# Two, two and two fewer matmuls on zeros ahead of the first GCN stage of an eight-core graph kernel

## The chip, the cores and the metric

The kernel runs on the eight cores of one Trainium2 chip: two dies, cores 0 to 3 and cores 4 to 7. Each core works on its own four graphs of a batch of 32 and talks to no other core. The metric is the device time of one execution in microseconds (us), taken on the slowest core; the figure of a kernel is the median over its runs. A core's span is the time from its first to its last instruction.

## The reference

`x` is (32, 256, 128): 32 graphs, 256 nodes, 128 features. `adj` is one 256 x 256 weighted adjacency for all graphs. Two blocks follow each other, each with a layer norm and a ReLU ahead of it and a residual around it. The first is a GCN of two layers and then four small LSTMs over windows of 1 to 4 nodes; the second is masked attention with four heads.

```python
h = max(layernorm(x), 0)
h = relu(einsum('ts,bsh->bth', adj, h @ Wg0 + bg0))
h = relu(einsum('ts,bsh->bth', adj, h @ Wg1 + bg1))
for p in range(1, 5):                    # windows of p nodes
    last = lstm_last(Wih[p-1], Whh[p-1], bih[p-1], bhh[p-1], windows(h, p))
    h = h.at[:, p-1::p, :].set(last)     # the last node of each window
x = x + h
h = max(layernorm(x), 0)
x = x + attention(h @ W, mask = adj == 0)
```

## The kernel before, in words

A core takes its four graphs as two streams (index s) of two graphs each (index b). Every engine has a list of stages written out by hand (`ORDER`, one list each for TensorE, ScalarE, VectorE, GpSimd and the store queue), and works through it strictly in that order; semaphores carry the data from engine to engine. In the profile the engines are PE (TensorE matmul), PEld (TensorE weight load), ACT (ScalarE), DVE (VectorE), POOL (GpSimd) and SP (the queue that issues most loads).

The loads come first. ACT issues the transposed adjacency `adjt` (256 KB, line 685). SP issues, in this order, the two graphs of stream 0 (`xn`, 128 KB each, line 413), the biases, the GCN weights, the two graphs of stream 1 (line 417), and then the LSTM weights and the rest.

The first layer norm of graph (s, b) goes through three engines. DVE takes the statistics (`LA` and `LG`, lines 788 and 794; `LV`, line 799) and subtracts the mean (`LB`, line 805); POOL raises the variance to the power -1/2 (`PW1`, line 458, result `rstd`); ACT applies scale and ReLU to the graph's two tiles (`LC`, line 702, two instructions, result `h_nat`).

TensorE's list begins with these stages, in this order:

- ahead of the list, `WARM_UP` matmuls on a tile of zeros (line 479); each is 128 rows by 512 columns in bf16, and nobody reads its result;
- `B0` (line 492): the row sums of `adjt`, four fp32 matmul instructions of 256 columns; ACT turns them into a bias (`B0c`, line 695), which needs the bias vector from POOL (`minus_bg`, line 454);
- `G1(0,0)` (line 516): `h_nat` of graph (0,0) times `adjt`, again four instructions of 256 columns. Ahead of it stand two further groups of zeros, `WARM_UP_STATS` matmuls (line 509) behind a wait for the statistics of the first graph and `WARM_UP_LATE` matmuls (line 512) behind a wait for its `rstd`; then comes the wait for `LC` of that graph;
- `C1` (line 500), which needs `B0c`; `G1(0,1)`; `G2(0,0)` (line 522, needs ACT's or DVE's copy `Z`, lines 707 and 810, of the G1 result); `G1(1,0)`; `G2(0,1)`; `G3(0,0)` (line 528, needs DVE's `H1`, line 816); `G2(1,0)`; `G3(0,1)`; and `G4(0)` (line 535), the second product with `adjt` for stream 0, which needs DVE's `Y1` (line 827).

From `G4(0)` on come ReLU (`H2`, line 713), the LSTM steps (lines 565 to 603), the second layer norm, and attention (scores line 648, transposes line 659, values line 679). DVE writes the residual (line 981) and SP stores four results (line 430). On DVE, the four statistics chains and the LSTM bias (`bias`, lines 776 to 780) stand ahead of `H1(0,0)`, `C1c` (line 821), `Z(1,0)`, `H1(0,1)`.

The lines that the change touches:

```python
WARM_UP, WARM_UP_STATS, WARM_UP_LATE = 12, 3, 4        # line 19
for _ in range(WARM_UP):                               # line 478
    mm(gate_ps[1][:, 1, :], warm[:, 0:P], warm[:], start=True, stop=True)
```

Of the kernel before, what the change touches and what calls it, by code (L numbers as in the profile page):

```python
# [15 lines left out]
MAX_SKIP = 4  # L16
BANK = 512
WORK_BANKS, GATE_BANKS = 4, 2
WARM_UP, WARM_UP_STATS, WARM_UP_LATE = 12, 3, 4
EPS = 1e-5  # L20
MASKED = 1e30
BIGGEST = 3e38
# [1010 lines left out]
```

How the kernel before makes its waits and increments, by code:

```python
        @block.sync  # L410
# [8 lines left out]
            for p in range(SPLIT_P):  # L419
                sp.dma_start(wih[:, p], wih_t[:, p]).then_inc(wih_in[p], 16)
            sp.dma_start(whh[:, 0:1], whh_t[:, 0:1]).then_inc(whh_in, 16)
            sp.dma_start(wih[:, SPLIT_P:], wih_t[:, SPLIT_P:]).then_inc(wih_rest_in, 16)
            sp.dma_start(whh[:, 1:], whh_t[:, 1:]).then_inc(whh_rest_in, 16)
            sp.dma_start(xt[:], x_t).then_inc(x_t_in, 16)
            sp.dma_start(wqkv[:], qkv_w).then_inc(qkv_w_in, 16)
            sp.dma_start(mask[:], adj_q).then_inc(adj_q_in, 16)
            for stage in ORDER["sync"]:
                name, s, b = stage
                sp.wait_ge(y_ready[s], ordinal("vector", ("OA", s, b)))
                sp.dma_start(out[:, s, b, :], y_t[:, s, b, :]).then_inc(stored, 16)
            sp.wait_ge(stored, STREAMS * SB * 16)
# [1 line left out]
        @block.gpsimd  # L434
        def _(pool):
            nc.gpsimd.memset(minus_half[:], -0.5).then_inc(zeroed, 1)
            nc.gpsimd.memset(ident[:], 0.0).then_inc(zeroed, 1)
            pool.wait_ge(zeroed, 2)
            nc.gpsimd.affine_select(out=ident[:], in_=ident[:], compare_op=ALU.not_equal, fill=1.0, base=0,
                                    pattern=[[-1, P]], channel_multiplier=1).then_inc(ident_ready, 1)
            nc.gpsimd.memset(ones[:], 1.0).then_inc(ones_ready, 1)
# [24 lines left out]
        @block.tensor  # L466
# [8 lines left out]
                return bank_of(use)  # L475
            pe.wait_ge(warm_ready, 1)
            for _ in range(WARM_UP):
```

## Time and profile before

| | |
|---|---|
| median of three runs | 92.01 us (91.93 to 92.21) |
| the profiled execution | 92.26 us |
| spans of its eight cores | 89.4 to 90.5 us |
| PE busy on the slowest core | 82.5 us, 91% of the span |
| DVE, ACT, POOL busy | 69.0, 64.0, 13.0 us |
| DMA | 4.47 MB, nearly all in the first fifth of the span |

The page shows the slowest core; each further view can be had for any core. The execution's time is 1.76 us above the longest span, which is what lies around the cores' own work. "PE busy" counts the matmuls with zeros too. The granted clock is a column of the profile, where 1.00 stands for the full 2.4 GHz and 0.50 for 1.2 GHz. The pace of the matmuls shows the same thing in another way, as the distance from one start to the next.

### The profile page before, as it was taken

How to read it: one execution, taken by the hardware profiler on the slowest of the kernel's cores; microseconds unless marked ns; L12 is line 12 of the kernel's file. 1: busy time of each engine (PE TensorE's matmuls, PEld its weight loads, DVE VectorE, ACT ScalarE, POOL GpSimd, SP SyncE). 2: the span in 40 equal slices, each digit the busy share in tenths (PEclk: the TensorE clock that was granted, in tenths of full speed). 3: DMA queues.
4: the chain of work that ended last, by engine and by line, in shares of the span. 5: the costliest groups of instructions: out<-in, count | busy, mean ns of one | idle time of the engine just before them, and what ended most of it. 6: DMA issues, size and time to landing. Idle time of an engine off the chain costs nothing.

```text
span 90.5 us, 2063 instructions; the slowest of 8 cores (89.4 to 90.5 us)
## 1 busy us (share of the span) xinstructions
PE 82.5 (91%) x625; PEld 69.2 (76%) x625; DVE 69.0 (76%) x279; ACT 64.0 (71%) x203; POOL 13.0 (14%) x25
## 2 busy tenths in 40 slices
PE   4999999999999899999999999969975998999950
PEld 1355898897999799999999999959554885865620
DVE  1098566368979976747989976897799999999980
ACT  4125440496999979696859967668299999999910
POOL 3045769300000000000050020050200000000000
PEclk9999999999999999999999999999999999999996
DMA  0989899500000000000000000000000000000032
GB/s 17 265 206 119 140 382 343 200 17 4 7 0 4 0 0 0 7 0 0 0 0 0 7 0 0 4 0 4 0 0 7 0 0 0 4 7 0 0 130 101
DMA packets 2890, 4.47 MB, mean 49 GB/s; under 512 B 448, under 2 KB 1856, under 8 KB 2880
## 3 DMA queue, kind: packets, MB, share of 16 engines
q1 hardware_dynamic: 2736, 4.08, 16.2%
q10 hardware_dynamic: 144, 0.26, 0.8%
q8 instruction: 5, 0.08, 0.4%
q14 instruction: 5, 0.04, 0.2%
HBM read 3.82 MB, written 0.52 MB: 48 GB/s over the span
## 4 chain that ended last, share of the span: by engine, by line
PE 77%; ACT 15%; DVE 4%; issue 2%; ACTq 0%; DVEq 0%
PE gate_ps L568 16%; PE gate_ps L603 12%; ACT probs L753 9%; PE gate_ps L565 7%; PE gate_ps L479 6%; ACT gate L723 4%; PE work_ps L535 4%; PE gate_ps L659 3%; PE work_ps L516 3%; PE work_ps L679 2%; PE gate_ps L679 2%; PE work_ps L659 2%; PE gate_ps L582 2%; PE gate_ps L627 2%; PE gate_ps L522 1%
## 5 line engine op out<-in xcount | busy, mean ns | idle before, releaser
L723 ACT ACTIVATE gate<-gate_ps,gate_bias 128x128 f32<-128x128 f32 (+2 forms) x78 | 26.4, 411 | 4.3 <-PE gate_ps L603 2.7
L753 ACT ACTIVATE probs<-probs,neg_max 128x256 f32<-128x256 f32 x32 | 15.8, 502 | 1.7 <-DVE neg_max L944 1.7
L568 PE MATMUL gate_ps<-h_t,wih 128*128 128x128 f32 (+1 forms) x104 | 16.8, 296 | 0.0
L568 PEld LDWEIGHTS gate_ps<-h_t,wih 128*128 128x128 f32 x104 | 14.4, 189 | 0.6 <-issue 0.2
L603 PE MATMUL gate_ps<-h_step,whh 128*128 128x128 f32 (+1 forms) x80 | 12.6, 291 | 0.0
L603 PEld LDWEIGHTS gate_ps<-h_step,whh 128*128 128x128 f32 x80 | 10.9, 190 | 0.2
L730 ACT ACTIVATE tanh_c<-cell 128x256 f32<-128x256 f32 (+2 forms) x22 | 7.9, 360 | 4.2 <-DVE cell L863 2.6
L464 POOL TENSOR_TENSOR rstd<-veps,minus_half 128x1 f32<-128x1 f32 (+1 forms) x6 | 3.5, 599 | 44.4 <-DVE veps L916 44.4
L479 PE MATMUL gate_ps<-warm 128*128 128x512 bf16 x12 | 5.3, 632 | 1.2 <-DVE warm L770 1.2
L753 ACT ACTIVATION_READ_ACCUMULATOR probs<-probs,neg_max 128x1 f32 x32 | 6.3, 196 | 0.0
L944 DVE CUSTOM_DVE_ANT_0 probs<-gate_ps,mask 128x256 f32<-128x256 f32 x16 | 6.0, 419 | 0.0
L944 DVE CUSTOM_DVE_ANT_0 probs<-work_ps,mask 128x256 f32<-128x256 f32 x16 | 6.0, 420 | 0.0
L858 DVE SCALAR_TENSOR_TENSOR cell<-gate 128x256 f32<-128x256 f32 (+2 forms) x10 | 3.8, 378 | 2.6 <-ACT gate L723 2.4
L648 PE MATMUL work_ps<-qk_t 32*128 32x256 f32 x32 | 4.6, 399 | 1.0 <-DVE neg_max L944 1.0
L648 PE MATMUL gate_ps<-qk_t 32*128 32x256 f32 x32 | 4.5, 398 | 0.9 <-DVE neg_max L944 0.5
L702 ACT ACTIVATE h_nat<-h_nat,rstd 128x128 f32<-128x128 f32 x8 | 2.7, 391 | 3.5 <-POOL rstd L458 3.5
L841 DVE SCALAR_TENSOR_TENSOR u<-gate 128x128 f32<-128x128 f32 (+2 forms) x12 | 3.9, 325 | 1.7 <-ACT gate L723 1.6
L659 PE MATMUL work_ps<-ident,probs 128*128 128x128 f32 x32 | 4.6, 277 | 0.1
L479 PEld LDWEIGHTS gate_ps<-warm 128*128 128x128 bf16 x12 | 1.6, 144 | 3.9 <-issue 2.8
L788 DVE BATCH_NORM_STATS2 stats<-xn 128x6 f32<-128x128 f32 x8 | 1.9, 284 | 3.5 <-DMA xn<-x_nat 3.5
L659 PE MATMUL gate_ps<-ident,probs 128*128 128x128 f32 x32 | 4.6, 276 | 0.0
L565 PE MATMUL gate_ps<-p_hi,w_hi 128*128 128x256 f32 x14 | 4.2, 309 | 0.3 <-ACT gate L723 0.3
(146 smaller groups left out, 194.1 us busy)
## 6 DMA issues: line engine op xcount, KB each, us to landing
xn<-x_nat SPq DMA_DIRECT2D x4, 128.0 KB, 4.5
wih<-wih_t SPq DMA_DIRECT2D x2, 256.0 KB, 5.8
wih<-wih_t SPq DMA_DIRECT2D x1, 512.0 KB, 9.0
whh<-whh_t SPq DMA_DIRECT2D x1, 512.0 KB, 11.1
xt<-x_t SPq DMA_DIRECT2D x1, 512.0 KB, 11.8
out<-y_t SPq DMA_DIRECT2D x4, 128.0 KB, 2.0
adjt<-adj_t ACTq DMA_DIRECT2D x1, 256.0 KB, 3.8
whh<-whh_t SPq DMA_DIRECT2D x1, 256.0 KB, 7.7
```

What stands on the lines that cost most here:

```text
L479: mm(gate_ps[1][:, 1, :], warm[:, 0:P], warm[:], start=True, stop=True)
L565: last = mm(gate_ps[s][:, part, at:at + n], w[:, p - 1, g, :], split_columns(s, i, lower), start=first and m == 0, stop=False, skip_group_ ...
L568: last = mm(gate_ps[s][:, part, at:at + n], wih[:, p - 1, g, :], window(s, i), start=first, stop=FIRST[i], skip_group_check=True)
L603: last = mm(gate_ps[s][:, part, at:at + n], w[:, g, :], src[:, s, 0:n], start=False, stop=fills_gates(stage), skip_group_check=True)
L648: last = mm(banks[head][:, qt * T:(qt + 1) * T], qk_t[rows, s, 0, b, qt * P:(qt + 1) * P], qk_t[rows, s, 1, b, :], start=True, stop=True, ...
L659: last = nc.tensor.transpose(dst[:, at:at + P], probs[:, s, stage[2], qt, kt * P:(kt + 1) * P], ident[:])
L723: nc.scalar.activation(gate[:, s, i % 2, g, 0:n], gate_ps[s][:, part, at:at + n], ACT.Tanh, bias=gate_bias[:, p - 1, g:g + 1], scale=(1.0 ...
L730: nc.scalar.activation(tanh_c[:, s, cell_slot(i), 0:n], cell[:, s, cell_slot(i), 0:n], ACT.Tanh, scale=0.5).then_inc(tanh_ready[s], 1)
L753: last = nc.scalar.activation(probs[:, s, stage[2], qt, :], probs[:, s, stage[2], qt, :], ACT.Exp, scale=-1.0, bias=neg_max[:, s, b, qt, h ...
L841: stt(out=u[:, s, 0:n], in0=gate[:, s, i % 2, GATE_I, 0:n], scalar=1.0, in1=gate[:, s, i % 2, GATE_G, 0:n], op0=ALU.add, op1=ALU.mult).the ...
L858: stt(out=now, in0=gate[:, s, i % 2, GATE_I, 0:n], scalar=1.0, in1=gate[:, s, i % 2, GATE_G, 0:n], op0=ALU.add, op1=ALU.mult).then_inc(c_r ...
L944: last = nc.vector.tensor_tensor_reduce(out=probs[:, s, stage[2], qt, :], in0=bank_of(use)[:, qt * T:(qt + 1) * T], in1=mask[:, qt, :], sc ...
```

## The change

Three constants. Two of the twelve matmuls on zeros at the start go, two of the three behind the wait for the statistics, and two of the four behind the wait for `rstd`. All waits stay, and so do all other instructions and their order on every engine.

```diff
-WARM_UP, WARM_UP_STATS, WARM_UP_LATE = 12, 3, 4
+WARM_UP, WARM_UP_STATS, WARM_UP_LATE = 10, 1, 2
```

## Rows read from the trace of the kernel before

**Rows 1.** All cores: span, mean granted TensorE clock.

```profile
core 1: 90.5 us, clock 0.992
core 2: 90.2 us, clock 1.000
core 3: 90.0 us, clock 0.999
...
core 6: 90.5 us, clock 0.992
core 7: 89.9 us, clock 1.000
```

**Rows 2.** Chain that ended last, core 1: start, us, engine, tile, line, count.

```profile
1.18 5.30 PE gate_ps L479 x12
6.48 1.23 PE work_ps L492 x4
7.71 0.65 PE gate_ps L509 x3
...
9.22 0.86 PE work_ps L516 x4
...
87.78 0.42 DVE y_t L981
```

**Rows 3.** Timeline, core 1, 5.5 to 14.5: start, us, instruction, [idle before <-releaser].

```profile
5.99 0.69 ACT L702 ACTIVATE h_nat<-h_nat,rstd 128x128 f32<-128x128 f32 x2 [3.35 <-POOL rstd L458]
...
9.02 0.70 POOL L458 TENSOR_TENSOR rstd<-veps,minus_half 128x2 f32<-128x2 f32 x1 [1.02 <-DVE veps L799]
9.06 1.03 PE L516 MATMUL work_ps<-adjt,h_nat 128*128 128x256 f32 x4
...
10.86 0.17 DVE L780 COPY gate_bias<-bias_sum 128x4 f32<-128x4 f32 x1
...
11.66 1.03 PE L516 MATMUL gate_ps<-adjt,h_nat 128*128 128x256 f32 x4
...
11.94 0.42 DVE L816 TENSOR_TENSOR h_t<-gate_ps,minus_bias 128x256 f32<-128x256 f32 x1 [0.92 <-PE gate_ps L522]
...
14.28 0.42 PE L535 MATMUL work_ps<-adjt,y_nat 128*128 128x256 f32 x1
```

**Rows 4.** The same view of core 3, 3.9 to 13.6.

```profile
6.43 0.49 DVE L788 BATCH_NORM_STATS2 stats<-xn 128x6 f32<-128x128 f32 x2 [1.09 <-DMA xn<-x_nat]
...
8.31 0.69 ACT L702 ACTIVATE h_nat<-h_nat,rstd 128x128 f32<-128x128 f32 x2 [0.83 <-POOL rstd L458]
...
9.15 1.10 PE L516 MATMUL work_ps<-adjt,h_nat 128*128 128x256 f32 x4
...
13.45 0.42 PE L535 MATMUL work_ps<-adjt,y_nat 128*128 128x256 f32 x1
```

**Rows 5.** Last step of the chain that ended last, core 3.

```profile
86.95 0.42 DVE y_t L981
```

**Rows 6.** Timeline, core 2, 5.4 to 8.7.

```profile
7.34 0.69 ACT L702 ACTIVATE h_nat<-h_nat,rstd 128x128 f32<-128x128 f32 x2 [4.70 <-POOL rstd L458]
...
8.55 0.38 PE L516 MATMUL work_ps<-adjt,h_nat 128*128 128x256 f32 x1
```

**Rows 7.** Timeline of PE, core 0, from the start.

```profile
1.18 4.27 PE L479 MATMUL gate_ps<-warm 128*128 128x512 bf16 x12 [1.18 <-DVE warm L770]
5.91 1.10 PE L492 MATMUL work_ps<-adjt,ones 128*128 128x256 f32 x4 [0.46 <-DMA adjt<-adj_t]
```

**Rows 8.** Timeline of PE, core 1, 68 to 71.

```profile
69.74 0.45 PE L648 MATMUL work_ps<-qk_t 32*128 32x256 f32 x1 [1.05 <-DVE neg_max L944]
```

**Rows 9.** Windows, core 1: PE, PEld, DVE, ACT, POOL busy, PEclk, DMA share, GB/s.

```profile
68.53:71.95 3.42, 2.37 (x28) 1.91 (x27) 3.42 (x26) 3.42 (x15) 0.00 (x0) 1.00 0.02 5
86.00:87.26 1.26, 1.26 (x18) 0.43 (x17) 1.05 (x3) 0.39 (x1) 0.00 (x0) 1.00 0.28 98
...
89.00:89.25 0.25, 0.00 (x0) 0.00 (x0) 0.00 (x0) 0.00 (x0) 0.00 (x0) 0.54 0.63 225
```

## The prediction

> **What bounds the kernel now.** I read four views, in this order. The list of cores comes first, because the time is that of the slowest one: the cores of this execution do not agree, cores 1 and 6 end at 90.5 us while cores 3 and 7 end at 90.0 and 89.9 [rows 1]. Something therefore differs from core to core, although all run the same list.
>
> The chain that ended last, on core 1, says where to look: from 1.18 us on it runs through PE alone, first the twelve matmuls on zeros, then B0, then the two later groups of zeros, and only then G1(0,0) [rows 2]. No entry of that stretch is a wait for data. So on this core the zeros are not filler in a gap; they are the path.
>
> The pace in that chain shows the clock. The twelve take 5.30/12 = 0.44 us each, the three behind B0 0.65/3 = 0.22 us each, for the same 512 columns [rows 2]. That is the factor of two between 1.2 and 2.4 GHz, and the rise came during B0: its four matmuls took 1.23 us, where four of the same shape take 0.86 us at the faster pace [rows 2]. Core 0 issued the same twelve in 4.27 us, so there the rise came after about seven of them (7 x 0.44 + 5 x 0.22 = 4.2) [rows 7]. The rise comes at a moment that differs from core to core, and the cores on which it comes late are the slowest ones.
>
> The third view is the timeline of the first 14 us on core 1 beside core 3. On core 1, G1(0,0) starts at 9.06 us while its input was ready at 5.99 + 0.69 = 6.68 us, 2.4 us earlier [rows 3]. On core 3 the second graph is what counts: its x landed late (DVE waits 1.09 us for it and starts the statistics at 6.43), so LC(0,1) runs from 8.31 to 9.00 behind a wait for rstd, and G1(0,1) starts at 9.15, right behind it [rows 4]. Core 3 is bound by a load, core 1 by the zeros.
>
> The fourth check is whether a lead at the front reaches the end. G4(0) starts at 14.28 us on core 1 and at 13.45 us on core 3, 0.83 us apart [rows 3, 4]. The last instruction of DVE starts at 87.78 and 86.95 us, again 0.83 us apart [rows 2, 5]. So a lead at 14 us is kept for 73 us, to the hundredth. The spans differ by only 0.5 us, since from that instruction to the end of the span core 3 takes 90.0 - 86.95 = 3.05 us and core 1 90.5 - 87.78 = 2.72 us: core 3's last stores took 0.3 us longer [rows 1, 2, 5].
>
> **The change part by part.** Only matmuls on zeros go; nothing is added or moved, on any queue.
>
> *Two of twelve.* On core 1 they run at the slower pace: 2 x 0.44 = 0.88 us [rows 2]. On a core with an early rise, such as core 0, they are at the faster pace, 2 x 0.22 = 0.44 us, and there B0 already waits 0.46 us for adjt, so nothing is gained at this point [rows 7].
>
> *What that costs behind it.* On core 1, B0 now comes before the rise and runs wholly at the slower pace, 2 x 0.86 = 1.72 in place of 1.23 us: 0.49 us are given back [rows 2].
>
> *Two of three and two of four.* These run after the rise: 4 x 0.22 = 0.87 us [rows 2]. Together core 1 gains 0.88 - 0.49 + 0.87 = 1.26 us at G1(0,0), which would start at 7.80 us, still behind its input at 6.68 us [rows 3].
>
> *What is late next on core 1.* G1(1,0) now starts at 11.66 us [rows 3]. The rstd of that graph is ready at 9.02 + 0.70 = 9.72 us, and LC takes 0.69 us, so it can start at about 10.5 us: a lead of at most 1.1 us [rows 3]. Then H1(0,0) on DVE, now at 11.94 us, cannot start ahead of the LSTM bias, whose last instruction ends at 10.86 + 0.17 = 11.03 us [rows 3]. From there DVE's copies follow one another without a gap, so 11.94 - 11.03 = 0.9 us is what G4(0) gains. Core 1 would end at 90.5 - 0.9 = 89.6 us. Core 6, with the same start, ends no later than that if its loads are no later.
>
> *The other cores.* On core 3 G1(0,1) cannot move: LC(0,1) is behind the load, not behind PE [rows 4]. It gains nothing and stays at 90.0 us. On core 2 the first x is late: LC(0,0) ends at 7.34 + 0.69 = 8.03 us, and G1(0,0), now at 8.55, can start about 0.05 us behind it; that is some 0.45 us, and 90.2 becomes 89.8 us [rows 1, 6]. Core 7 is at 89.9 us before any gain [rows 1].
>
> *The sum.* The slowest core would be core 3 at 90.0 instead of core 1 at 90.5: 0.5 us less, 92.26 - 0.5 = 91.76 us for the profiled execution. That execution stands 0.25 us above the median of 92.01, so 91.5 us for the median. Which core has the late load, and which the longer stores, is drawn anew in each execution; here both fell on core 3. With the shorter stores of core 1 on it the gain would be 0.8 us. I take 0.55 us, nearer to the row that I have than to the other, and forecast 91.45 us.
>
> *An idle PE.* With fewer zeros PE has gaps. On core 3, G1(0,1) stays at 9.15 us [rows 4], and ahead of it go four zeros at the faster pace (0.87 us) and two of the twelve (0.44 us if the rise is early there): up to 1.3 us in which PE is idle, in one gap or in several. The trace has one like it, 1.05 us ahead of the scores at 69.74 us, and the granted clock is 1.00 through that stretch [rows 8, 9]. On the other hand it is 0.54 in 89.00:89.25, hence falling to 1.2 GHz, after PE had been idle since about 87.3 us, 1.7 us before [rows 9]. I price the gap at nothing, being close to the first row; the price if I am wrong is the second rival's. The Trainium skill speaks against the change here: "TensorE: Matmul & The Clock Gate", section "HAM oscillation — how this bites in real kernels", tells of kernels whose gaps between bursts of matmuls send the array back to the half rate, burst after burst. Whether gaps of this size do so is what the two rows leave open.
>
> **The rivals.**
>
> *Loads bound more than one core (no change).* If in most executions some core has its x still later than core 3 had, the zeros were filler on the core that matters. For it: cores 2, 3 and 7 are bound by loads at 89.8 to 90.0 us. Against it: none of these is above 90.0 us, and 90.5 was the slowest. A load 0.3 us later than core 3's leaves 90.3 us, a gain of 0.2: 91.8 us.
>
> *The loads come earlier (a full gain).* Without the late loads every core moves like core 1, by 0.9 to 1.26 us: 92.01 - 1.1 = 90.9 us. For it: the runs behind the median are not all like the profiled one. Against it: of eight cores three were held by a load.
>
> *The clock falls back or rises later (slower).* Place: the stretch from the rise to G1(1,0), at the gaps where the zeros were, and ahead of B0 where adjt is late (0.46 us on core 0 [rows 7]). It decides once a gap behaves like the 1.7 us one and not like the 1.05 us one [rows 8, 9]. Price: PE would work at half pace until the next rise. At the start that took 7 x 0.44 = 3.1 us of work on core 0 and about 5.9 us on core 1 [rows 2, 7]; half of it is lost, 1.5 to 3.0 us. From 91.5 this makes 93.0 to 94.5 us. One core in eight is enough, since the slowest counts; for the median it has to happen in most executions.
>
> **How the numbers follow.** The forecast, a gain bounded by loads at 0.3 to 0.8 us: 0.55. The full gain: 0.19. Loads hide it: 0.14. The clock: 0.12. About 0.3%, 0.28 us, is what a measurement can tell from no change; 92.01 - 0.28 = 91.73 us. The first two are faster, 0.74; the third is the same, 0.14; the fourth slower, 0.12. The forecast's own range is 91.2 to 91.75 us. The range for 8 in 10 takes in the full gain and loads that hide nearly all of it, and leaves out the clock: 90.9 to 92.1 us.
>
> **What would show it right or wrong.** Right: ten matmuls at line 479, one at 509, two at 512; G1(0,0) at about 7.8 us on a core where the rise comes in or behind B0; the slowest core one whose LC at line 702 waits for rstd behind a DMA of xn; G4(0) on it at 13.3 to 13.5 us, and from there to DVE's last instruction the same 73.5 us as before. Wrong on the clock: L516 at twice its 0.86 us behind a gap, or B0 and G1 both at the slower pace. Wrong on the path: a slowest core whose G4(0) is still at 14.3 us, or a lead at 14 us that is lost before 87 us. Wrong on the size: all cores alike at 89.5 us or below.

## The result and the profile after

The changed kernel is faster by 0.7%: ratio 0.9931 to the kernel before, 95% interval 0.9911 to 0.9951, over 20 runs of each. At the 92.22 us that the kernel before took in the same set this is 0.64 us. The ratios, here and in the table of the experiments, leave out runs counted as slow, in practice the highest runs of a kernel: five of the twenty here, six of e1's twelve, four of e3's, three of e10's, one each of e2's and e8's. Over all runs the medians are 91.88 (90.96 to 93.07) and 92.22 us (91.93 to 92.61), a gain of 0.34 us. The forecast was 91.45 us, a gain of 0.55 us, in a range of 90.9 to 92.1.

The spread is the second result. Before, the 20 runs lie within 0.7 us; after, within 2.1 us. The list of cores of the profiled execution (92.51 us) shows one reason. Four of its eight lines, each with span and mean granted TensorE clock:

```profile
core 0: 88.9 us, clock 1.000
...
core 2: 89.1 us, clock 0.998
core 3: 89.1 us, clock 0.999
core 4: 90.7 us, clock 1.000
```

Six cores end between 88.9 and 89.1 us, below every core of before [rows 1]. Core 5 ends at 89.7 us, and core 4 alone at 90.7 us decides the time.

Core 2 is the counterpart of core 1 before, a core on which the clock rises late. Its chain that ended last (start, us, engine, tile, line, count):

```profile
1.18 4.45 PE gate_ps L479 x10
5.63 1.56 PE work_ps L492 x4
7.19 0.22 PE gate_ps L509
7.40 0.43 PE gate_ps L512 x2
7.83 0.86 PE work_ps L516 x4
...
86.39 0.42 DVE y_t L981
```

It answers [rows 2] line by line. Ten zeros at the slower pace take 4.45/10 = 0.45 us each. B0 is slower than before, 1.56 in place of 1.23 us, since most of it now lies ahead of the rise. One and two zeros follow at 0.22 us. G1(0,0)'s own stretch begins at 7.83 in place of 9.22 us, 1.39 us earlier. That is the exchange the sum described, with 0.33 us given back by B0 where it said 0.49.

Core 4 is late twice. The first time is the kind that the prediction had, a late x and adjt. Lines of its timeline (DVE, ACT, PE):

```profile
5.79 0.49 DVE L788 BATCH_NORM_STATS2 stats<-xn 128x6 f32<-128x128 f32 x2 [4.67 <-DMA xn<-x_nat]
...
6.18 1.10 PE L492 MATMUL work_ps<-adjt,ones 128*128 128x256 f32 x4 [0.55 <-DMA adjt<-adj_t]
...
7.65 0.69 ACT L702 ACTIVATE h_nat<-h_nat,rstd 128x128 f32<-128x128 f32 x2 [5.00 <-POOL rstd L458]
...
8.40 1.13 PE L516 MATMUL work_ps<-adjt,h_nat 128*128 128x256 f32 x4 [0.18 <-ACT h_nat L702]
...
13.76 1.93 PE L535 MATMUL work_ps<-adjt,y_nat 128*128 128x256 f32 x8
```

G1(0,0) stands right behind LC, and LC behind the statistics of an x that landed at 5.77 us. G4(0) starts at 13.76 us, 0.87 us later than on core 2 (12.89). The second time is one that the prediction did not have. The chain that ended last there runs through another load, the first LSTM weights:

```profile
3.52 1.95 SPq L418
...
5.51 9.10 DMA wih<-wih_t
...
14.66 0.62 POOL w_hi L449
...
15.36 1.28 POOL w_lo L451
...
16.77 0.71 PE gate_ps L565 x4
...
88.02 0.42 DVE y_t L981
```

One issue on the load queue (the bias vector, line 418) took 1.95 us where the six ahead of it took 0.38 to 0.43. The weights behind it were issued at 5.51 us and took 9.10 us to land. POOL splits them (`W`, lines 449 and 451) until 16.64 us, and only then can the first LSTM matmul start, at 16.77 us. The last G1 had let go of PE before that: PE's timeline shows what it waited for.

```profile
15.53 1.03 PE L516 MATMUL work_ps<-adjt,h_nat 128*128 128x256 f32 x4
16.77 0.35 PE L565 MATMUL gate_ps<-h_hi,w_hi 128*128 128x256 f32 x1 [0.22 <-POOL w_lo L451]
```

From G4(0) to DVE's last step core 4 takes 74.3 us where core 2 takes 73.5. So of the 1.63 us by which its last step is later (88.02 against 86.39), 0.87 was there at G4(0), from x and adjt, and 0.76 came behind it, where the chain runs through the weights.

### The profile page after: what moved, and what is told of

Same layout as the page of the kernel before. It is cut to its first block, busy times and chain, and to the rows that moved or that the text cites. A ratio compares the mean times of both kernels' runs of the same rounds, so it can differ in the third digit from the quotient of the medians.

```text
span 90.7 us, 2051 instructions; the slowest of 8 cores (88.9 to 90.7 us)
## 1 busy us (share of the span) xinstructions
PE 81.3 (90%) x619; PEld 67.8 (75%) x619; DVE 69.6 (77%) x279; ACT 64.3 (71%) x203; POOL 13.1 (14%) x25
## 4 chain that ended last, share of the span: by engine, by line
PE 55%; ACT 16%; DMA 10%; DVE 6%; SPq 5%; issue 3%; POOL 2%; ACTq 0%; DVEq 0%
PE gate_ps L568 16%; PE gate_ps L603 12%; DMA wih<-wih_t 10%; ACT probs L753 9%; PE gate_ps L565 6%; ACT gate L723 6%; PE gate_ps L659 3%; PE work_ps L679 2%; PE gate_ps L679 2%; SPq L418 2%; PE work_ps L659 2%; PE gate_ps L627 2%; POOL w_lo L451 1%; PE gate_ps L582 1%; PE gate_ps L648 1%
## 5 line engine op out<-in xcount | busy, mean ns | idle before, releaser
L479 PE MATMUL gate_ps<-warm 128*128 128x512 bf16 x10 | 4.4, 631 | 1.2 <-DVE warm L770 1.2
L876 DVE SCALAR_TENSOR_TENSOR h_step<-gate,tanh_c 128x128 f32<-128x128 f32 (+1 forms) x10 | 3.1, 308 | 1.8 <-ACT tanh_c L730 1.6
```

## The experiments

All eleven change the three counts of zeros, or one wait on the load queue; the triple stands for `WARM_UP, WARM_UP_STATS, WARM_UP_LATE`. They ran in three sets. The kernels of a set, and the kernel before, ran on one chip, and the three sets on three chips. Since each run lists the spans of eight cores, there are two readings of each kernel: its time, which is that of the slowest core, and the median over the spans of all cores in all of its runs, which says what an ordinary core does.

| kernel | zeros | set | median over all runs (before) | ratio, 95% interval | median core span (before) |
|---|---|---|---|---|---|
| e1 | 10, 3, 4 | 1 | 93.37 (92.48) | 0.9964, 0.9922 to 1.0007 | 89.8 (90.1) |
| e2 | 12, 1, 2 | 1 | 92.57 (92.48) | 0.9995, 0.9964 to 1.0027 | 89.7 (90.1) |
| e3 | 10, 1, 2, bulk held | 1 | 92.61 (92.48) | 0.9992, 0.9958 to 1.0027 | 90.0 (90.1) |
| e4 | 4, 0, 0 | 1 | 93.19 (92.48) | 1.0084, 1.0055 to 1.0114 | 90.4 (90.1) |
| e5 | 10, 1, 2 | 2 | 91.69 (92.27) | 0.9926, 0.9895 to 0.9957 | 89.25 (90.0) |
| e6 | 12, 0, 0 | 2 | 91.33 (92.27) | 0.9893, 0.9851 to 0.9935 | 89.1 (90.0) |
| e7 | 14, 0, 0 | 2 | 91.88 (92.27) | 0.9940, 0.9908 to 0.9972 | 89.3 (90.0) |
| e8 | 10, 5, 4 | 2 | 92.41 (92.27) | 1.0008, 0.9982 to 1.0034 | 89.9 (90.0) |
| e9 | 12, 1, 2 | 3 | 92.07 (92.22) | 0.9972, 0.9945 to 0.9999 | 89.4 (90.0) |
| e10 | 12, 0, 0 | 3 | 92.04 (92.22) | 0.9964, 0.9940 to 0.9988 | 89.3 (90.0) |
| e11 | 12, 0, 0, bulk held | 3 | 92.20 (92.22) | 1.0004, 0.9982 to 1.0027 | 89.6 (90.0) |

e6 has six runs, e4 ten, the others twelve.

**Either half alone: e1 and e2.**

```diff
-WARM_UP, WARM_UP_STATS, WARM_UP_LATE = 12, 3, 4
+WARM_UP, WARM_UP_STATS, WARM_UP_LATE = 10, 3, 4
```

> Ten zeros at the start instead of twelve, the later groups of three and four left as before. Theory A (zeros are on the path of the core whose clock rises late, loads bound the rest): on that core two zeros at the slow pace go, 0.88 us, and B0 gives back 0.49 us, so G1(0,0) moves by 0.4 us and the time falls by 0.3 to 0.4 us, ratio 0.996 to 0.997. Theory B (only the count of zeros matters, all alike): 2 of the 6 removed, a third of the gain of the whole change or 0.2 us, ratio 0.998. Theory C (the rise comes later when fewer zeros stand ahead of it): no gain or a loss.

Measured: the median core gains 0.3 us, as theory A has it, yet the time falls apart into two groups. Six runs of twelve lie at 91.86 to 92.93 us and six at 93.81 to 94.17 us, and in each of the six one single core ends at 92.0 to 92.4 us; of the 35 runs of before in this set, none but one far outlier has a core above 91.2 us. The profiled run is of the upper group, with core 2 at 92.0 us. PE's timeline there (start, us, ..., idle before and what ended it):

```profile
1.18 4.45 PE L479 MATMUL gate_ps<-warm 128*128 128x512 bf16 x10 [1.18 <-DVE warm L770]
6.24 2.04 PE L492 MATMUL work_ps<-adjt,ones 128*128 128x256 f32 x4 [0.61 <-DMA adjt<-adj_t]
8.07 1.49 PE L509 MATMUL gate_ps<-warm 128*128 128x512 bf16 x3
9.36 1.41 PE L512 MATMUL gate_ps<-warm 128*128 128x512 bf16 x4
10.60 1.03 PE L516 MATMUL work_ps<-adjt,h_nat 128*128 128x256 f32 x4
```

All ten zeros are at the slower pace. They end, adjt is not there, and PE is idle for 0.61 us. B0 then takes 2.04 us (1.03 at the faster pace), the three zeros behind it start 0.43 us apart on average ((9.36 - 8.07)/3), and only in the next group does the pace change. The rise, which on no core of the profiled run of before came later than B0, came near 10 us, and G1(0,0) starts at 10.60 us in place of 9.06. With two fewer zeros at the start one core is 1.5 us slower; for the other five upper runs there are spans only. This is the prediction's third rival, in the place it named, ahead of B0 where adjt is late; theory C is right for this core and theory A for the others.

The second half alone:

```diff
+WARM_UP, WARM_UP_STATS, WARM_UP_LATE = 12, 1, 2
```

> Twelve zeros at the start as before, one and two in the later groups. Theory A: four zeros at the fast pace go on every core, 0.87 us at G1(0,0) where its input is ready by then; with the loads of a late core as the bound, the time falls by 0.4 to 0.8 us, ratio 0.991 to 0.996, nearly all that the whole change gives. Theory B: two thirds of the gain of the whole change, 0.4 us. Theory C: as much as or more than the whole change.

Measured: no change, 0.9995; theory A had asked for 0.991 to 0.996, so this was a miss. The median core does gain 0.4 us. The chain that ended last on the slowest core, core 6 at 90.8 us, begins so:

```profile
0.73 5.94 DMA xn<-x_nat
...
7.75 0.71 POOL rstd L458
...
8.86 0.40 ACT h_nat L702
...
9.30 1.13 PE work_ps L516 x4
```

The first x landed at 6.67 us, on core 1 of before at about 4.1. From there it is statistics, rstd, LC and G1(0,0) at 9.30 us, and no zero is in that chain. Whether loads of that kind bound the slowest core in the other runs of this set, before and after alike, is not shown; for them there are spans only.

**Too few zeros: e4.**

```diff
+WARM_UP, WARM_UP_STATS, WARM_UP_LATE = 4, 0, 0
```

> Four zeros at the start, none in the later groups: PE falls idle before adjt lands. Theory A with the clock rival (an idle PE is late at the fast pace): PE is idle from about 2.9 us to 4.4 or later, B0 and the first G1s run at twice 0.86 us on most cores, the rise comes 1 us or more later than with ten zeros, G4(0) later than 13.5 us on the slowest core, time 1 to 3 us above the changed kernel. Rival (zeros do nothing for the clock that the real matmuls don't do, loads bound the first stage): G1(0,0) starts right behind LC(0,0) at 6 to 7 us and the time is that of the changed kernel or 0.2 us below.

Measured: 0.8% slower than before; the changed kernel, which is in other sets, has a ratio 1.5% lower, so theory A's 1 to 3 us are met. Core 2 of the profiled run, PE's timeline:

```profile
1.18 1.89 PE L479 MATMUL gate_ps<-warm 128*128 128x512 bf16 x4 [1.18 <-DVE warm L770]
5.12 2.04 PE L492 MATMUL work_ps<-adjt,ones 128*128 128x256 f32 x4 [2.05 <-DMA adjt<-adj_t]
7.51 2.05 PE L516 MATMUL work_ps<-adjt,h_nat 128*128 128x256 f32 x4 [0.35 <-ACT h_nat L702]
9.35 1.06 PE L500 MATMUL work_ps<-gcn,minus_bias 128*128 128x128 f32 x4
```

B0 and G1(0,0) take twice their 1.03 us, on all eight cores of this run (2.04 and 2.05 us), behind 1.4 to 2.8 us of idle PE. The G1s start as early as the loads allow, at 6.7 to 8.0 us, and the chain then loses it again at half pace. So the zeros are worth something, and what they are worth is the rise of the clock by the time the real work starts.

The thirteen profiled runs can be counted together. On every core the zeros begin at 1.18 us; the rise is the first entry of the granted clock in the core's trace. On 92 of the 104 cores PE has no idle time between the first zero and the rise, and the rise comes between 3.9 and 7.2 us. On the twelve others PE is idle in between, and on nine of them, the eight of e4 and core 2 of e1, the rise comes at 9.1 to 11.8 us. The other three go unharmed: core 4 of the changed kernel (0.55 us of idle PE, rise at 5.9 us), core 6 of e2 (0.57 and 7.2 us) and core 2 of e8 (0.28 and 7.1 us). So every late rise has an idle PE ahead of it, but an idle PE does not always bring a late rise. What decides is open.

A gap behind the rise did no harm in the first stage of any profiled run. The longest is ahead of B0 on core 1 of e3, where the rise came at 3.9 us (line 493 there, since that kernel has one line more):

```profile
6.57 1.10 PE L493 MATMUL work_ps<-adjt,ones 128*128 128x256 f32 x4 [1.75 <-DMA adjt<-adj_t]
```

That is as long as the 1.7 us after which the prediction saw the clock fall at the end of the span [rows 9], and B0 behind it ran at the faster pace. In e10 PE of core 2 is idle for 1.22 us ahead of G1(0,0), and the four matmuls behind it take 1.10 us in the chain below. The Trainium skill, "TensorE: Matmul & The Clock Gate", section "HAM oscillation — how this bites in real kernels", says that gaps between bursts keep bringing back the half rate. No run here shows that in the first stage: the gaps that harm in e1 and e4 lie ahead of the first rise, which the section is not about.

**The bulk loads held back: e3.** On the load queue, ahead of the later LSTM weights (line 422):

```diff
+            sp.wait_ge(wih_in[0], 16)
             sp.dma_start(wih[:, SPLIT_P:], ...)
```

> The changed kernel, with one wait added on the load queue: the bulk loads (the later LSTM weights, xt, the attention weights, the mask) are issued only once the first LSTM weights have landed. Theory A2 (what now ends late is a core whose first LSTM weights land late, as on core 4 of the profiled execution, where POOL's w_lo ended at 16.6 us, and the bulk behind them shares the DMA engines): they land 1 to 3 us earlier on the late cores, the spread of the runs shrinks from 91.0 to 93.1 towards 91.0 to 91.8, the median falls by 0.3 us or more below that of the changed kernel. Rival (the lateness is in the issue, not in shared bandwidth: on core 4 one issue on the load queue took 1.95 us where others take 0.43): spread and median stay as those of the changed kernel. A cost of its own would show as waits for xt at line 734, for the mask on DVE or for wih_rest at line 568.

Measured: no gain, 0.9992, and the spread does not shrink (91.7 to 93.8 us). On all eight cores POOL starts on the first LSTM weights at 10.2 to 11.7 us, where the profiled run of the changed kernel has 10.1 to 14.7. That the hold did this is not shown: the profiled runs of e6 and e7 have 9.7 to 11.1 us without it, and in e3 the issue of line 418 was not late on any core (0.43 to 0.60 us). The slowest core of the profiled run, core 1, waits for the first x to land at 6.17 us, and three other cores now wait 0.8 to 1.4 us for xt.

**The changed kernel once more, and two zeros moved: e5 and e8.**

e5 has no edit: it is the changed kernel itself.

> The changed kernel once more (10, 1, 2), beside the others of this set. Theory D (with ten zeros at the start, PE runs dry before adjt lands on some core; where that core's clock has not risen by then, the rise comes some 3 us later): two groups of runs, most with a slowest core of 89.3 to 90.3 us, a quarter or more with one core of 91 us or above. Theory A alone (loads and late rises bound, no fall-back): one group, at 0.4 to 0.7 us below the kernel before.

Measured: 0.9926, as at first, now with all twelve runs in one group, 91.1 to 92.4 us, and no core at 91 us. The slowest core of the profiled run waits for adjt and x (B0 behind 1.28 us of idle PE, LC(0,0) behind an x that lands at 6.2 us) and its clock had risen before. Theory A's size is met; theory D's second group did not come in this set.

```diff
+WARM_UP, WARM_UP_STATS, WARM_UP_LATE = 10, 5, 4
```

> As many zeros as the kernel before, 19, but two of the twelve stand in the middle group: (10, 5, 4). Theory D: the gap ahead of B0 is what counts, so two groups of runs as with (10, 3, 4): about half of the runs with one core at 92 us or above, slower than before by 1% or more in the median over all runs. Rival (what counts is the number of zeros or the work on PE's path): one group of runs, the same time as the kernel before.

Measured: in eleven runs the time of before, within the noise, and one run at 94.20 us with a single core at 92.4 us. So the number of zeros on the path sets the ordinary time, as theory A and the rival say. The outlier looks like those of e1 in its spans and appeared once in twelve, not in half of the runs, so theory D had the frequency wrong. In the profiled run core 2 has B0 behind 0.28 us of idle PE, and there the rise still comes within B0. Why late rises were rarer in this set is open.

All sets together, a core at 91.5 us or above (a limit chosen after the runs) occurs in ten of 68 runs with ten zeros at the start, six in e1, three in e3 and one in e8. It occurs in none of 66 runs with twelve or fourteen, and in none of the kernel before in these sets but three far outliers at 99 us and more. e3 has the changed kernel's counts, so ten zeros can cost that kernel such runs too, though neither e5 nor its own twenty runs have one.

**All zeros at the start: e6, e7, e9, e10, e11.**

```diff
+WARM_UP, WARM_UP_STATS, WARM_UP_LATE = 12, 0, 0
```

> All zeros at the start: (12, 0, 0), one fewer than the changed kernel in all. Theory D: PE is busy until 6.3 us on a core with a late rise, so hardly any core runs dry before adjt; no second group of runs, and G1(0,0) on a late-rise core at 7.6 to 7.8 us, as early as in the changed kernel; 0.4 to 0.8 us below the kernel before, with the slowest cores bound by the landing of x and adjt. Rival (the late groups keep the clock up): some L516 at twice its 0.86 us behind a gap, slower than the changed kernel.

e10 is the same kernel, twelve runs in the third set.

> (12, 0, 0) once more, since its six runs gave a wide interval: 0.6 to 1.0 us below the kernel before, ratio 0.989 to 0.994, no run with a core of 91 us or above unless the kernel before has such runs too. If loads land as late as in the first set, ratio 0.995 or above, like that of the others.

Measured: 0.9893 with six runs, more than was expected, and 0.9964 with twelve in another set, a miss of the first range and as the second case had it; no core at 91 us in either. With twelve zeros PE is busy until 6.3 us on a late core, and in the profiled run of e6 G1(0,0) starts between 6.5 and 7.7 us and all cores end between 88.9 and 89.3 us, so the late groups are not needed to keep the clock up. In the profiled run of e10 the loads were late again. Core 2 there, the slowest, from the chain that ended last:

```profile
0.73 5.29 DMA xn<-x_nat
...
8.74 1.10 PE work_ps L516 x4
```

```diff
-WARM_UP, WARM_UP_STATS, WARM_UP_LATE = 12, 3, 4
+WARM_UP, WARM_UP_STATS, WARM_UP_LATE = 14, 0, 0
```

> (14, 0, 0): PE busy until 7.15 us on a late-rise core, 5.9 us on an early one. Theory D: no second group at all; on late-rise cores G1(0,0) at 8.0 us, 0.25 us later than with twelve, elsewhere bound by the loads, so the time is that of (12, 0, 0) or up to 0.2 us more, and below the kernel before by 0.3 to 0.7 us. Theory A alone: 0.2 us worse than (12, 0, 0) and no better spread.

Measured: 0.9940, one group, 91.2 to 92.4 us. All eight B0 run at the faster pace (1.03 to 1.07 us), and G1(0,0) starts at 7.2 to 8.0 us: safe, and for that 0.2 us later on the ordinary core than with twelve. In time it is 0.4 us above e6 by the ratios, where up to 0.2 was expected, though the two intervals overlap.

e9 has the edit of e2 once more.

> (12, 1, 2) once more, beside (12, 0, 0). If its missing gain in the earlier set came from loads that landed late in that set on most executions, and the zeros are on the path otherwise, it now falls below the kernel before by 0.3 to 0.7 us, ratio 0.992 to 0.997, and stays 0.2 to 0.6 us above (12, 0, 0), for its three more zeros at the fast pace, 0.65 us. Rival (the four late zeros are hidden behind loads in any set, the gain of the whole change is from the first two): same as the kernel before once more, ratio 0.998 or above.

Measured: 0.9972, just above the range that was expected, with the median core 0.6 us earlier than before. (12, 0, 0) beside it, expected 0.2 to 0.6 us lower, is no better, 0.9964, though it has three zeros fewer.

e11 is (12, 0, 0) with the wait of e3 on the load queue.

> (12, 0, 0) with the bulk loads held until the first LSTM weights have landed. If late LSTM weights set the slowest core of some runs, the highest runs fall by 0.3 us or more and the median by 0.1 to 0.3 us against (12, 0, 0). Rival (x and adjt are what lands late, and the hold only delays xt, waits of 0.8 to 1.4 us at line 734): the same as (12, 0, 0) or up to 0.3 us slower.

Measured: the rival. 1.0004, 0.4% above (12, 0, 0), with 0.4 to 1.8 us of waiting for xt on five cores of the profiled run. On core 3, from the chain that ended last:

```profile
3.98 6.43 DMA wih<-wih_t
...
11.27 8.93 DMA xt<-x_t
...
20.22 0.02 ACT xt L735
```

xt is issued at 11.27 us, lands at 20.20, and ACT, which works in order, stands still until then.

No version here is shown to beat the changed kernel: in the one set that has both, the intervals of (12, 0, 0) and of the changed kernel overlap (e6 and e5), and the other pair, 0.9964 and 0.9931, is from different sets.

## Why the prediction was right, and where it was not

*What bounds.* Right. On a late-rise core the zeros are the path; with them gone G1(0,0) came at 7.67 and 7.76 us on cores 2 and 3, which the sum had at 7.80. The median core gives the same in other words: 0.3 us from the first two zeros (e1), 0.4 and 0.6 us from the four later ones (e2, e9), 0.75 us from all six (e5). The parts add up on the ordinary core.

*What of it is left on the slowest core.* Right in size and in kind: a core held by a load takes over, and the gain is 0.64 us, or 0.34 over all runs, of the 1.26 that the path loses. The slowest core ends at 90.1 us in the median of the twenty runs, where the sum had 90.0. It was half right on which load. The prediction had only x behind LC; on core 4 of the profiled run that was 0.87 us, and the first LSTM weights at POOL, which in the rows of before never came last, were 0.76 us more. In e2, e5 and e10 it was x or adjt.

Two steps failed without showing in the total, and that is luck. *The other cores* put 89.6 to 90.0 us on cores of one execution and took them as a bound for all; in the twenty runs the slowest core lies between 89.2 and 91.3 us. *What is late next* let only 0.9 us reach G4(0), because H1(0,0) would stand behind the LSTM bias on DVE. On core 2 it did not:

```profile
9.68 0.16 DVE L780 COPY gate_bias<-bias_sum 128x4 f32<-128x4 f32 x1
10.55 0.42 DVE L816 TENSOR_TENSOR h_t<-gate_ps,minus_bias 128x256 f32<-128x256 f32 x1 [0.71 <-PE gate_ps L522]
...
12.89 1.93 PE L535 MATMUL work_ps<-adjt,y_nat 128*128 128x256 f32 x8
```

The x of stream 1 had landed by 6.8 us there, on core 1 of before at 8.3, so the DVE work ahead of the bias was done earlier. G4(0) came at 12.89 us in place of the 14.28 of core 1 before, so the whole 1.39 us reached it. On core 1 H1(0,0) does start right behind the bias, but at 10.50 us, before the 11.03 of the prediction. Six cores end at 88.9 to 89.1 us, below the 89.6 that it gave: the ordinary cores gained more than it said, and the slowest one less than they.

*A lead at 14 us reaches the end.* Right where nothing else is late. From G4(0) to DVE's last step core 2 takes 86.39 - 12.89 = 73.5 us, as in [rows 2, 3] and [rows 4, 5]. On core 4 it is 88.02 - 13.76 = 74.3 us, since the weights come in between, and its G4(0) is later than the 13.3 to 13.5 us that were to show the prediction right. On core 0 G4(0) starts at 11.92 us and the end is at 85.93, 74.0 us: half a microsecond of the earliest lead was lost behind G4(0), and ACT waited 0.5 us for xt there. That nothing downstream would be late was checked against starts of 13.4 us and above, and holds only for those.

*An idle PE, priced at nothing.* This is the step that was wrong in kind. (It sends to the second rival for its price; the clock is the third.) I looked at gaps behind the rise, like the one on core 3 [rows 4, 8], and those are harmless in the first stage of every profile here, up to 1.75 us. The gap that can cost is the one ahead of B0 before the rise, and it was in the third rival only as an aside, with 0.46 us on a core whose rise had come before [rows 7]. In the profiled run of e1 one core was 1.5 us slower behind such a gap, and the spans of five more of its twelve runs look alike. For the changed kernel itself it isn't settled: its profiled run, 92.51 us, shows late weights and no missed rise, B0 on core 4 being at the faster pace behind 0.55 us of idle PE. For the other four of its five highest runs, with slowest cores at 90.8 to 91.3 us, there are spans only. Two of these have a lone core up (91.3 and 90.8 us), as e1 has; one has two neighbouring cores up (91.1 and 90.7 us), like the profiled run of e2 (90.8 and 90.7 us), where loads were late on both. The chance of 0.12 was for the median, and the median did not go that way.

*The size.* 0.55 was forecast, 0.64 measured by the ratio and 0.34 over all runs. The profiled execution of before stands 0.04 us above the median of the larger set, 92.22, and not 0.25 as against the first three runs; so the forecast of 91.45 was low as a level, by 0.4 us against the median of all runs, and close as a difference.

## What to carry to other kernels

Work that only warms an engine stands in its queue like any other: cost it by the pace at which it runs, take off what the real work behind it loses by running earlier and slower, and see on which core it is the path. In these runs it paid to keep enough of it to span most landings of the first operand on cores whose clock had not yet risen; behind the rise it could go. When the metric is the slowest of eight cores, look at the ordinary core and at the slowest apart, and look at the highest runs too: a change can make the ordinary core faster and a late core more frequent.

## What the runs showed of the hardware

The column of the granted clock is no guide to the first rise. It reads 1.00 from 0 us on on core 2 of e1, whose mean is 1.000, while its matmuls ran at half pace until about 10 us. The trace's first entry for the clock of that core is at 10.11 us, and the column shows 1.00 for the time before it. The pace of the matmuls and that first entry agree; on core 1 of before the entry is at 7.10 us, within B0.

The spans of cores go together in pairs. Over 90 runs of the kernel before, from the three sets and without three far outliers, the spans of cores 0 and 1 have a correlation of 0.46, those of 2 and 3 of 0.62, 4 and 5 of 0.30, 6 and 7 of 0.56, and those of other pairs 0.03 on average. The landings of the first loads do not go together that way. Over the 13 profiled runs, the landing of the first x has a correlation of -0.35 to -0.59 within these pairs, and that of adjt -0.36 to -0.68: where it is late on one core of a pair it tends to be early on the other, as in e2, where the first x landed at 6.67 us on core 6 and at 3.98 on core 7. What binds the spans together is open.
